# VectorE work in the tables' stage of a graph transformer: angles moved and merged, rows laid over all partitions, four hidden products at one place

### Which function is being tuned?

```python
ph = noise_levels * freqs                      # 32 frequencies
emb = concatenate([sin(ph), cos(ph)], axis=-1)
cond = silu(emb @ f_w1 + f_b1) @ f_w2 + f_b2   # [1250, 16]
for i in range(4):
    y = cond_layer_norm(x, cond, s1_w[i], s1_b[i], b1_w[i], b1_b[i])
    x = x + sparse_attention(y, src, dst, wq[i], bq[i], wk[i], bk[i], wv[i], bv[i], wo[i], bo[i])
    y = cond_layer_norm(x, cond, s2_w[i], s2_b[i], b2_w[i], b2_b[i])
    x = x + relu(y @ m_w1[i] + m_b1[i]) @ m_w2[i] + m_b2[i]
# around it: x = layernorm(x0 + x); then layernorm(x + segment_sum(x[dst] * edge_weight, src) @ weight.T)
# cond_layer_norm: (x - mean) * rstd * (1 + cond @ sw + sb) + cond @ bw + bb
```

### What was edited?

- The conditioning weights lie over all 128 partitions with 1024 columns, and the biases in 128 further columns on the first 80 partitions (before: 69 partitions with 2048 columns). Loads, stores and reloads of the stacks follow; the reload has six transfers for the weights instead of one.
- The angle times its frequency and the turns (with the quarter turn as bias) are made on ScalarE; VectorE rounds in one instruction, subtracts in three, and clamps in one; the quarter turn goes in as the bias of the sine. VectorE's steps stand at groups 10 to 13 instead of 4 to 9.
- The register load for a group's sum is issued right after the sum of the group before.
- The four hidden products stand at group 24 in banks 4 to 7 (before: 13 and 15, banks 6 and 7), the four SiLUs at ScalarE's group 28 (before 17), and the later steps some groups later.
- Two instead of five tiles have their statistics in the stage; the first tile's conditioning, centering and norming come into its last groups. The falls 1 to 3 are spread over the first three value products. GpSimd splits the first weights before the tables are done.

```diff
-FALLS_AT = {"v0": (1, 2, 3), "qk2": (4,), ...
+FALLS_AT = {"v0": (1,), "v1": (2,), "v2": (3,), "qk2": (4,), ...
+W_COLS = CKINDS * LAYERS * C16 * D // P
+ROW_COLS = W_COLS + P
+B_ROWS = KINDS * LAYERS * D // P
-            row_raw = sb("row_raw", [KINDS + CKINDS * C16, LAYERS * D], F32, prep)
+            row_raw = sb("row_raw", [P, ROW_COLS], F32, prep)
+        def y1_row(l, n):
+            return y1[:, (n + (0 if l else 2)) % 3, :]
+        def cond_bank(l, n):
+            if n >= NT:
+                return 0
+            if l == 0:
+                return 2 * ((n + 1) % 2) if n else 6
+            return 2 * (n % 2)
             def load_stacks(l, w, b, loaded):
-                sp.dma_start(stacks[0:SLOTS * C16, w, :],
-                             w_stack[:, :, w, bass.ds(l, 1), :].rearrange("i j k o d -> (i j) k (o d)")).then_inc(loaded, 16)
+                for i in range(SLOTS):
+                    sp.dma_start(stacks[i * C16:(i + 1) * C16, w, :],
+                                 w_stack[i, w, bass.ds(l, 1), :, :].rearrange("k o j d -> (o j) k d")).then_inc(loaded, 16)
...
# GpSimd
-                    if l == 0 and t == EARLY_STATS - 1:
-                        pool.wait_ge(tables_done, 1)
+                    if l == 0 and t == 1:
                         for n in range(AHEAD_PIECES):
                             first_rest(n)
# ScalarE
+            def turns_of_noise():
+                act.wait_ge(noise_in, 32)
+                act.wait_ge(turns, 1)
+                act.activation(sin_a[:], sin_a[:], ACT.Identity, scale=fcol[:, 0:1]).then_inc(turns, 1)
+                act.wait_ge(turns, 2)
+                act.activation(sin_b[:], sin_a[:], ACT.Identity, bias=fcol[:, 1:2], scale=1.0 / TWO_PI).then_inc(turns, 1)
             def sines():
                 act.wait_ge(sin_ready, 1)
-                act.activation(sin_a[:], sin_a[:], ACT.Sin).then_inc(emb_ready, 1)
+                act.activation(sin_a[:], sin_a[:], ACT.Sin, bias=fcol[:, 2:3]).then_inc(emb_ready, 1)
-            between = {6: (biases,), 8: (lambda: row_hi(0),), 13: (sines,), 17: tuple(lambda i=i: silu(i) for i in range(4)), 21: (lambda: row_hi(1),),
-                       28: (cond_copy,), 31: (lambda: row_hi(2),), 39: (cond_stack,),
+            between = {6: (biases,), 8: (lambda: row_hi(0),), 12: (turns_of_noise,), 18: (sines,), 28: tuple(lambda i=i: silu(i) for i in range(4)), 21: (lambda: row_hi(1),),
+                       34: (cond_copy,), 31: (lambda: row_hi(2),), 42: (cond_stack,),
# VectorE
             def group(n):
...
-                base = dve.value_load(grow_i[0:1, n:n + 1], min_val=0, max_val=N - WIN)
+                base = bases.pop()
...
                 dve.tensor_tensor(both, both, sums.rearrange("p k (t w) -> p k t w", w=WIN), ALU.add).then_inc(e_chain, 1)
+                if n + 1 < NG:
+                    load_base(n + 1)
                 if n + AHEAD < NG:
                     weigh(n + AHEAD)
             def angles(step):
                 if step == 0:
...
-                    link(dve.tensor_scalar(sin_a[:], sin_a[:], fcol[:, 0:1], None, ALU.mult))
-                    link(dve.tensor_scalar(sin_b[:], sin_a[:], 1.0 / TWO_PI, None, ALU.mult))
+                    dve.tensor_scalar(fcol[:, 0:1], fcol_i[:], TWO_PI / 16.0, None, ALU.mult).then_inc(turns, 1)
                 elif step == 1:
-                    link(dve.tensor_scalar(sin_b[:], sin_b[:], fcol[:, 1:2], None, ALU.add))
-                    link(dve.tensor_scalar(sin_b[:], sin_b[:], MAGIC, None, ALU.add))
-                    link(dve.tensor_scalar(sin_b[:], sin_b[:], -MAGIC, None, ALU.add))
+                    dve.wait_ge(turns, 3)
+                    link(dve.tensor_scalar(sin_b[:], sin_b[:], MAGIC, -MAGIC, ALU.add, ALU.add))
                 elif step < 5:
                     link(dve.scalar_tensor_tensor(out=sin_a[:], in0=sin_b[:], scalar=-TURN[step - 2], in1=sin_a[:], op0=ALU.mult, op1=ALU.add))
-                else:
-                    link(dve.tensor_scalar(sin_a[:], sin_a[:], fcol[:, 2:3], PI_IN, ALU.add, ALU.min))
-                    dve.tensor_scalar(sin_a[:], sin_a[:], -PI_IN, None, ALU.max).then_inc(sin_ready, 1)
+                    if step == 4:
+                        dve.tensor_scalar(sin_a[:], sin_a[:], fcol[:, 3:4], fcol[:, 4:5], ALU.max, ALU.min).then_inc(sin_ready, 1)
-            def row_rest(i, half_):
+            def row_rest(i):
...
-            between = {**{4 + n: (lambda n=n: angles(n),) for n in range(6)},
-                       **{15 + 9 * i + n: (lambda i=i, n=n: row_rest(i, n),) for i in range(2) for n in range(2)},
-                       **{NG - EARLY_STATS + t: (lambda t=t: early_stats(t),) for t in range(EARLY_STATS)}}
+            between = {1: (lambda: angles(0),), **{9 + n: (lambda n=n: angles(n),) for n in range(1, 5)},
+                       16: (lambda: row_rest(0),), 24: (lambda: row_rest(1),),
+                       NG - AHEAD - 2: (lambda: early_stats(0),), NG - AHEAD - 1: (lambda: early_stats(1),),
+                       NG - AHEAD: (first_centered,), NG - AHEAD + 1: (first_normed,)}
...
-            for step in range(4):
-                first(0, step)
+            def start():
+                wait, center, norm, y_lo_ = normed(0)
+                center(1)
+                norm(1)
+                fall(0)
+                first_stats(2)
+                y_lo_(0)
+                center(2)
+                norm(2)
+                first_stats(3)
+                y_lo_(1)
+                center(3)
+                norm(3)
+                first_stats(4)
# TensorE
             def hidden_cond(i):
...
-                elif i >= 2:
-                    pe.wait_ge(hsilu, i - 1)
...
-                mm(ps[0:C16, (6 + i % 2) * 512:(6 + i % 2) * 512 + hi - lo], f_w1[rows, :], sin_a[rows, cols], True, True).then_inc(hraw, 1)
+                mm(ps[0:C16, (4 + i) * 512:(4 + i) * 512 + hi - lo], f_w1[rows, :], sin_a[rows, cols], True, True).then_inc(hraw, 1)
-            between = {3: (turn_biases,), 13: (lambda: hidden_cond(0), lambda: hidden_cond(1)), 15: (lambda: hidden_cond(2), lambda: hidden_cond(3)),
-                       24: (make_cond,), 35: (turn_cond,)}
+            between = {NG - AHEAD - 2: (first_cond,), 3: (turn_biases,), 24: tuple(lambda i=i: hidden_cond(i) for i in range(4)),
+                       30: (make_cond,), 38: (turn_cond,)}
-            first(0, 0)
-            pe.wait_ge(tables_done, 1)
             for step in range(1, 4):
                 first(0, step)
```

More of the change, by code:

```diff
@@ L82 @@
 ACT_L_AT = {1: (6,), 2: (7,), 3: (8,), 4: (9,)}
-FALLS_AT = {"v0": (1, 2, 3), "qk2": (4,), "v5": (5,), "qk3": (6,), "qk4": (7, 8), "v7": (9,)}
+FALLS_AT = {"v0": (1,), "v1": (2,), "v2": (3,), "qk2": (4,), "v5": (5,), "qk3": (6,), "qk4": (7, 8), "v7": (9,)}
 FALL = 2.0e27
@@ L150, in build @@
         l_dram = nc.dram_tensor("l_table", [NT, P, N], F32).ap()
-        w_stack = nc.dram_tensor("w_stack", [SLOTS, C16, CKINDS, LAYERS, D], BF16).ap()
+        w_stack = nc.dram_tensor("w_stack", [SLOTS, CKINDS, LAYERS, C16, D], BF16).ap()
         b_stack = nc.dram_tensor("b_stack", [3, KINDS, LAYERS, D], BF16).ap()
@@ L174, in build @@
         f_one = sb("f_one", [1, P], F32)
-        fcol = sb("fcol", [P, 3], F32)
+        fcol = sb("fcol", [P, 5], F32)
         fcol_i = sb("fcol_i", [P, 1], I32)
         with ExitStack() as prep:
-            row_raw = sb("row_raw", [KINDS + CKINDS * C16, LAYERS * D], F32, prep)
-            row_part = [sb("row_part0", [KINDS + CKINDS * C16, LAYERS * D], BF16, prep)]
+            row_raw = sb("row_raw", [P, ROW_COLS], F32, prep)
+            row_part = [sb("row_part0", [P, ROW_COLS], BF16, prep)]
         with ExitStack() as fin:
@@ L256, in build @@
         with ExitStack() as prep:
-            row_part += [sb(f"row_part{i}", [KINDS + CKINDS * C16, LAYERS * D], BF16, prep) for i in (1, 2)]
+            row_part += [sb(f"row_part{i}", [P, ROW_COLS], BF16, prep) for i in (1, 2)]
             bias_rows = sb("bias_rows", [BIAS_ROWS, P], F32, prep)
@@ L292, in build @@
             sem(n) for n in ("noise_in", "f_in", "bias_in", "x_in", "src_in", "weight_in", "dst_in"))
[L293 to L296, removed]
+        pre_set, rows_in, rchain, row_parts, stack_out, stack_set, ones_set, row_tail_set = (
+            sem(n) for n in ("pre_set", "rows_in", "rchain", "row_parts", "stack_out", "stack_set", "ones_set", "row_tail_set"))
+        pchain, dchain, f_set, sin_ready, emb_ready, hraw, hsilu, turns = (
+            sem(n) for n in ("pchain", "dchain", "f_set", "sin_ready", "emb_ready", "hraw", "hsilu", "turns"))
         cond_raw, cond_hi, cond_parts, cond_turned, cstack_set, iota_set, iota_cast = (
@@ L432, in _ @@
             for k, name in enumerate(("s1_w", "s2_w", "b1_w", "b2_w")):
-                rows = slice(KINDS + k * C16, KINDS + (k + 1) * C16)
-                sp.dma_start(row_raw[rows, :].rearrange("j (l d) -> j l d", l=LAYERS),
```

(112 more changed lines are left out.)

### Where does the old version spend its time?

How to read it: one execution, slowest core, us unless ns; L and a number is a source line. 1 busy time by engine, 2 the same in 40 slices (tenths; PEclk the granted TensorE clock), 3 DMA queues, 4 the chain that set the end, 5 groups by cost and what they waited for, 6 DMA issues and landing times.

```text
span 1759.0 us, 28420 instructions
## 1 busy us (share of the span) xinstructions
PE 1707.5 (97%) x10800; PEld 1475.3 (84%) x10800; DVE 1207.6 (69%) x2217; ACT 838.4 (48%) x1538; POOL 392.6 (22%) x482
## 2 busy tenths in 40 slices
PE   5897999999999999999999999999999999999998
PEld 3565889889888889988878898998889889889886
DVE  8799767567755766758565586687557658586544
ACT  7686445445533544545424454455236445453321
POOL 2004301001661200102823010017512001037101
PEclk9899999999999999999999999999999999999999
DMA  3055534233210523423102342233104224242021
GB/s 132 1 137 205 174 112 135 94 101 123 84 31 12 158 83 100 136 94 124 37 24 75 101 150 85 95 126 88 36 15 150 91 80 150 93 136 101 1 97 64
DMA packets 63876, 168.48 MB, mean 96 GB/s; under 512 B 5957, under 2 KB 24250, under 8 KB 63735
## 3 DMA queue, kind: packets, MB, share of 16 engines
q10 hardware_dynamic: 23040, 102.41, 17.6%
q1 hardware_dynamic: 40700, 64.25, 11.7%
HBM read 145.04 MB, written 16.99 MB: 92 GB/s over the span
## 4 chain that ended last, share of the span: by engine, by line
PE 88%; DVE 8%; issue 2%; ACT 1%; DVEq 1%; POOL 0%; POOLq 0%; ACTq 0%
PE ps L1592 76%; PE ps L1835 9%; PE ps L1726 2%; DVE CW L1162 2%; DVE left L1128 1%; DVE prob L1345 1%; PE ps L2062 1%; DVE y L1261 1%; DVEq L1158 1%; DVE PT_lo L1361 0%; DVE y L1254 0%; DVE CW L1234 0%; DVE left L1122 0%; ACT right L805 0%; DVE bn L1314 0%
## 5 line engine op out<-in xcount | busy, mean ns | idle before, releaser
L863 ACT ACTIVATE prob<-prob,nmax 128x1250 f32<-128x1250 f32 x160 | 214.7, 1342 | 196.2 <-DVE nmax L1345 196.2
L881 ACT ACTIVATE PT_hi<-ps 128x512 fp32r<-128x512 f32 (+1 forms) x400 | 226.7, 588 | 166.6 <-PE ps L1835 166.5
L1361 DVE TENSOR_TENSOR PT_lo<-ps,PT_hi 128x512 fp32r<-128x512 f32 (+1 forms) x400 | 269.2, 677 | 43.8 <-ACT PT_hi L881 38.8
L1345 DVE CUSTOM_DVE_ANT_0 prob<-ps,Lr 128x1250 f32<-128x1250 f32 x160 | 232.3, 1452 | 30.8 <-PE ps L1592 30.6
L1835 PE MATMUL ps<-ident,prob 128*128 128x128 f32 (+1 forms) x1600 | 224.9, 271 | 2.5 <-DVE PT_lo L1361 2.5
L1592 PE MATMUL ps<-PT_hi,v_hi 128*128 128x256 f32 (+1 forms) x800 | 226.6, 283 | 0.7 <-DVE PT_lo L1361 0.7
L1592 PE MATMUL ps<-PT_lo,v_hi 128*128 128x256 f32 (+1 forms) x800 | 225.2, 281 | 0.0
L1592 PE MATMUL ps<-PT_hi,v_lo 128*128 128x256 f32 (+1 forms) x800 | 224.7, 281 | 0.0
L1835 PEld LDWEIGHTS ps<-ident,prob 128*128 128x128 f32 (+1 forms) x1600 | 188.3, 141 | 39.0 <-DVE PT_lo L1361 10.1
L1592 PE MATMUL ps<-yT,wqk_hi 128*128 128x512 f32 (+1 forms) x768 | 213.2, 365 | 0.0
L1592 PE MATMUL ps<-k_hi,q_hi 128*128 128x512 f32 (+2 forms) x480 | 186.1, 388 | 0.0
(11 more groups left out here) (212 smaller groups left out, 3487.4 us busy)
## 6 DMA issues: line engine op xcount, KB each, us to landing
Lr<-l_table ACTq DMA_DIRECT2D x160, 625.0 KB, 3.8
piece<-in_L_gnn_m_w_dram SPq DMA_DIRECT2D x32, 256.0 KB, 2.7
w_table<-CW SPq DMA_DIRECT2D x5, 1250.0 KB, 7.3
prob<-w_table SPq DMA_DIRECT2D x10, 625.0 KB, 3.9
x<-in_x_dram SPq DMA_DIRECT2D x2, 2304.0 KB
CW<-CW SPq DMA_DIRECT2D x7, 625.0 KB
piece<-in_L_gnn_wo_dram SPq DMA_DIRECT2D x16, 256.0 KB, 4.1
piece<-in_L_gnn_wq_dram SPq DMA_DIRECT2D x15, 256.0 KB, 2.9
```

The source lines that it names most:

```text
L863: act.activation(buf, buf, ACT.Exp, bias=nmax[:, i % 4:i % 4 + 1], scale=-1.0, accum_out=prob[:, i % 3, N:N + 1]).then_inc(S["exped"], 1)
L881: act.activation(o, i, ACT.Copy).then_inc(S["pt_hi"], 1)
L1345: dve.tensor_tensor_reduce(prob[:, i % 3, 0:N], ps[:, off:off + N], Lr[:, i % LBUFS, :], -1.0, BIG, ALU.add, ALU.min, nmax[:, i % 4:i % 4 ...
L1361: dve.tensor_tensor(lo, i, hi.bitcast(F32), ALU.subtract).then_inc(S["pt_split"], 1)
```

### How fast was the old version?

| what | value |
|---|---|
| median of 3 runs | 1760.89 us |
| the profiled execution: time, span | 1760.8 us, 1759.0 us |
| busy: PE, DVE, ACT, POOL | 97%, 69%, 48%, 22% of the span |
| VectorE busy, 0 to 150 us | 125.92 us |
| TensorE busy, 0 to 150 us | 111.50 us |
| ScalarE busy, 0 to 150 us | 114.82 us |
| granted TensorE clock, 50 to 60, 60 to 70, 80 to 90 us | 0.81, 0.84, 0.66 |
| end of the tables (L1228) | 143.02 us |

### Faster or slower?

Run time went down by 1.1%.

The kernel with the change takes 1742.37 us (median of 4 runs, 1740.77 to 1742.77) against 1760.95 us before: a ratio of 0.9894 with a 95% interval of 0.9877 to 0.9911, or 18.6 us less.

The account below looks back on a forecast made before the run. The prediction took TensorE to bound the kernel over its span, but VectorE to set the pace in the first 143 us, where the tables are summed; its terms summed to 9.7 us, so 1751 us, range 1745 to 1757.

Parts of the forecast that it names:

- the register load: Tables' stage, groups with angles: load issued a group earlier removes the 0.38 us wait before the sum; about 1.5 us.
- the stall at the hidden products: Tables' stage: four banks end the wait for activations, but products and ScalarE's run remain; 1.5 us of 5.53 us.
- the gain behind the tables: Behind the stage: first tile already normed and two falls later, but these stay on VectorE; about 1 us.
- The remainders of the rows: Tables' stage, VectorE: four remainders of 1.21 us become two of about 1.36 us; 2.1 us.
- The angles: Tables' stage: five passes of about 0.5 us leave VectorE, two to ScalarE and three merged; 2.5 us.
- The last five groups: Stage's end: three of five statistics leave, one tile's two normalizing passes come in; 1.1 us.
- The rival that TensorE would be left at its lower clock: Small products: lower clock for eight groups or more, doubling 1.6 us each, giving 1765 us; chance of slower 0.06.

### Why was the prediction wrong?

The forecast was 1751 us, a gain of 9.9 us, from the stage that sums the tables in 56 groups, in which VectorE was to set the pace; measured were 1742.4 us and 18.6 us. The direction and the place were right: the whole gain lies in the tables' stage, whose end came from 143.02 to 123.51 us. The steps that failed are two terms that were too small by far, the register load above all and the stall at the hidden products; a third, the gain behind the tables, is not to be seen.

**The main cause: the register load.** Before each group's sum VectorE loads a register with the column to add at; the change issues that load a group earlier. It was priced at 1.5 us, by the 0.38 us that stood before the sum in the groups with angles, and taken to be hidden everywhere else. With the load alone put back in front of the sum, the kernel after took 1748.6 instead of 1742.4 us and its tables ended 5.9 us later; with the load alone moved ahead, the kernel before took 1751.5 instead of 1760.9 us (ratio 0.9953, interval 0.9935 to 0.9972, or 5 to 11 us). So by the medians this one line is worth 6 to 9 us of the 18.6. The groups with angles are only 1.4 us of the 5.9 (four groups), and 2.4 us where the kernel before has six of them. The rest of the 5.9 is a few hundredths in every plain group, one without extra work (1.62 against 1.585 us), 1.5 us in the last five groups, where there is little in VectorE's queue to hide behind, and gaps of 0.2 to 0.7 us ahead of the sum in single groups, for which the profile shows no releaser ("issue") and which are gone with the load ahead, but for 0.28 us at the first group. The forecast read a VectorE that is "filled by its own three passes" from busy times that overlap by up to 0.09 us. The two periods, 1.59 and 1.65 us in turn, already showed something else in it, and the chain of waits of the kernel before names it: the load (DVEq L1158; DVEq is VectorE's sequencer) stands on it, mostly with 0.18 us, in some 40 of the 56 groups, plain ones for the most part.

```profile
26.51 0.18 DVEq L1158
26.90 0.74 DVE CW L1162
...
28.10 0.18 DVEq L1158
```

With the load ahead another engine takes over the pace, which the forecast did not see. In the chain of the tables' stage TensorE has 72.7% in the kernel after and 57.0% with the load alone moved ahead, against 19.0% before and 18.0% with the load put back. The chain of the kernel after, where 24 products are those of two groups:

```profile
48.01 3.19 PE ps L1645 x24
```

Two groups take TensorE 3.19 us, and two plain periods are 3.17 us. So a plain group had only these hundredths to gain on VectorE, and has none left there; this last is read from the chain, and no run tests it. The Trainium skill says in Perfetto Trace Analysis, Sequencer Loop, that a sequencer pushes engine instructions into a queue and starts control instructions itself; the trace agrees as far as it goes: with the load in front, 0.38 us of idle time stands between a finished pass and the next sum in the groups with angles, and with the load issued behind the sum before, none.

**The stall at the hidden products.** VectorE stood 5.53 us while TensorE made the hidden products of the noise embedding and waited for ScalarE's SiLUs to free a bank. The stall was to shrink by 1.5 us, since TensorE "still needs some 3.7 us for the products" and ScalarE's run takes 4.6 us. In the trace after it shrank by 5.0 us, to 0.50. The 3.7 us was a sum of lengths in two pairs, 1.25 us and, at a granted clock of 0.59, 2.06 us; the four products together took 1.26 us. And ScalarE's run, from its first table load to the next column, took 4.35 us, which its lead covered. By the runs this part alone, on the kernel before, is worth 1 to 4 us (1756.6 us, ratio 0.9984, interval 0.9975 to 0.9994), and 3.4 us of the stage in its trace; part is given back at the conditioning, the stall at the small products that follow the SiLUs, which grew from 6.16 to 7.37 us. That it is the four banks that did it is not so: with two banks and the new places the kernel after took 1742.3 us, the same, and on the kernel before the banks alone and the places alone gave 1756.8 and 1757.0 us. The stall needed two things, a bank to wait for and a ScalarE that came late; that ScalarE was late because it had waited 6.01 us for the angles is read from the trace and not tested.

**Behind the tables** 1 us was to be gained, by the first tile's norm being ready and the falls coming later. No gain is to be seen: from the end of the tables to the end of the span the kernel after takes 1616.7 us and the one before 1616.0. Nor is a loss shown: the eight traces of this case have 1615.4 to 1616.7 us there, and the kernel after with the register load put back, which is the same program behind the tables, has 1615.4. In the timeline after, the split of the first tile into high and low parts, ScalarE's part first, and VectorE's behind it:

```profile
128.69 0.60 ACT L1034 ACTIVATE yT<-ps 128x512 fp32r<-128x512 f32 x1 [1.30 <-DMA w_table<-CW]
...
129.32 0.69 DVE L1307 TENSOR_TENSOR yT<-ps,yT 128x512 fp32r<-128x512 f32 x1 [1.76 <-ACT yT L1034]
...
130.07 0.80 PE L1645 MATMUL ps<-wv_hi,yT 128*128 128x512 f32 x1 [2.94 <-DVE yT L1307]
```

The split of the first tile waits for the store of the weight table, which starts only when the tables are done. It came 5.2 us behind their end (128.69 - 123.51), much as before (147.77 - 143.02 = 4.8), so a tile normed earlier brings nothing forward here. A second wait is new: the change puts GpSimd's splits of the first weights, some 10 us, in between its reciprocal roots for the second and the third tile's norm, and VectorE stands 0.97 us for the latter. In the chain of waits and in VectorE's timeline of the kernel after:

```profile
120.50 4.92 POOL wv_lo L621 x4
...
131.64 0.75 DVE L1302 SCALAR_TENSOR_TENSOR y<-y,rs,ps 128x512 f32<-128x512 f32 x1 [0.97 <-POOL rs L660]
```

With the register load put back the tables end later, VectorE has no such wait, and the rest is 1.3 us shorter (1615.4), of which this wait would be 0.97. After that VectorE works through norms, statistics and falls with few breaks (28.2 of the 30 us from 130 us on). This is read from the traces; no run changes the parts behind the tables alone, so why the forecast gain did not come stays open in part.

**The terms that held.** The remainders of the rows gave 2.1 us as forecast. The angles gave 5.3 us: 1.4 us is the load's by the run with the load put back and 2.4 us by the run with the load alone ahead, which leaves 3.9 or 2.9 us for the passes and their waits, against 2.5 us forecast. The last five groups gave 2.8 us, 1.3 us of it without the load, against 1.1 us forecast. These are shares of the traces; no run changes the angles, the rows or the statistics alone. The group behind the sine and its table loads, which had taken 1.1 us more than a plain one, takes no more than that in the new place; this was no term of the sum. The rival that TensorE would be left at its lower clock did not come in the stage: where 0.66 was granted before (80 to 90 us, with the conditioning in it), it was 0.87 between 70 and 80 us, where the conditioning stands now, and 0.96 between 80 and 90 us. Behind the tables it was 0.55 between 130 and 136 us, near the lower of the two levels (1.2 GHz), after TensorE had worked for 2.1 of the 6 us before; a pair of value products took 1.06 us there and 0.63 at full clock behind 136 us. The chain of waits does not run over these products, and the kernel before has such a stretch too (0.51 between 145 and 147 us).

### What carries over to other kernels?

Where one engine sets the pace, look at the starts of the same instruction in successive rounds, and account for the period to the hundredth: an instruction that is not counted as busy, such as a register load ahead of a dynamic address, hides in an overlap of lengths, and it costs most where the queue behind it is short. Price it in every round, not only in those where the profile marks idle time, look for it on the chain of waits, and price the next engine's period as well, since that is where the gain ends. When a stall needs two things to meet, a cure for either removes most of it, and the part that carries the name of the change may be worth nothing beside the other.

### What did the runs show of the hardware?

Four hidden products issued together took as long as two. The products of the first half of the nodes read partitions 0 to 63, those of the second half 64 to 127. In two pairs, each within one half, a pair took 1.25 us (x4 at 65.47 us in the timeline with two banks); all four together took 1.26 us. The ends of matmuls are modelled, but the starts agree: the next group's first product starts 1.20 us behind the first of the four and 1.18 us behind the first of a pair. The timeline of TensorE in the kernel after:

```profile
61.89 1.26 PE L1645 MATMUL ps<-sin_a,f_w 64*16 64x512 f32 x8
```

The Trainium skill says in TensorEngine Tiling (Array Packing), Key Properties, that different tiles of the array can load weights and multiply in parallel; the trace agrees, with 1.26 against twice 1.25 us.

A change of ScalarE's table cost no more than the load itself here. ScalarE after, at the SiLUs:

```profile
63.38 1.28 ACT L799 ACT_TABLE_LOAD   x1
64.68 1.75 ACT L799 ACTIVATE hcond<-ps,f_b 16x512 f32<-16x512 f32 x4
66.44 1.28 ACT L829 ACT_TABLE_LOAD   x1
67.73 3.88 ACT L829 ACTIVATE right<-iota_h,near 128x280 fp8e4<-128x280 f16 x9
```

Each function starts 1.29 to 1.30 us behind the start of its load, and the way there and back with four SiLUs takes 4.35 us (67.73 - 63.38). The Trainium skill gives in ScalarE: Activation LUTs, What ACT_TABLE_LOAD costs, 1.28 us for the load, which the trace has too, and 2.66 us for a switch with its drain. By that the two switches and the SiLUs would have been about 7 us, an estimate from that page; here the measured 4.35 us decides.
